# A ViT tower on one core: GpSimd instead of VectorE spreads the attention's keys over the heads

## Chip, cores, metric

One core of one Trainium2 chip. The metric is the device time of one execution in microseconds. Each time is that of the whole program: a two-dimensional Fourier transform of 192 image planes, a tokenizer, one attention layer and one expert layer. The engines are TensorE (PE in the rows), VectorE (DVE), ScalarE (ACT), GpSimd (POOL) and SyncE (SP).

## The reference

64 images of 3 channels become 17 tokens of 192 features each. The attention has 12 heads of 16 features, with low-rank projections. In short:

```
h   = tokens(x)                                  # [64, 17, 192], from the spectrum's magnitudes
q   = h @ V_Q @ U_Q + bias_q                     # k and v alike, rank 96
qm  = einsum('bhsd,dr->bhsr', split(q), M_U)
km  = einsum('rd,bhtd->bhrt', M_V, split(k))
a   = softmax(einsum('bhsr,bhrt->bhst', qm, km) / 4)
h   = layernorm(h + merge(einsum('bhst,bhtd->bhsd', a, split(v))))
h   = layernorm(h + experts(h))                  # 8 experts, the two best by router
```

All arithmetic is float32.

## The kernel before

The program has three phases with a barrier between them: `dft_phase`, `token_attention_phase` and `expert_phase`. The order of each engine's work is written out by hand, one block for each engine, and the blocks are tied by semaphores: each engine works through its own list in order, and a wait holds up everything behind it on that engine.

`token_attention_phase` first makes the tokens, two positions of all images at a time. GpSimd gathers spectrum rows (`gather`, L704), ScalarE sorts them by sign, TensorE multiplies them with the weights, and projections follow that leave the queries `qm` and the keys `k` in SBUF, 96 features (6 heads of 16) on the partitions and two halves of the features. The last VectorE step of this part is the copy of `qm` (L1040), which raises `qm_copied` to `PAIRS + 1`.

Then the attention stage runs over `GROUPS` = 8 groups g: four blocks of `GB` = 16 images, times two halves of the heads. Heads are not split by small matrix products. Instead the keys of an image are spread: the 17 keys are written once for each of the 6 heads of the half, and the rows that don't belong to the head are made zero by a mask (`of_head`). So one product of 96 rows gives the scores of 6 heads, 6 x 17 = 102 columns. The spread keys of a group are 16 images x 102 = 1632 elements on each of 96 partitions, in `k_heads`, which has two buffers (`g % 2`). What is done for one group:

- `spread_k(g)`: keys times mask into `k_heads` (L1051), which raises `k_spread`. From the third group on it waits on `score_mm` until the scores of group g - 2 are done, because it overwrites their buffer.
- `scores(g)` on TensorE (L832, 16 products, 32 records in the trace), needs `k_spread` and the end of the shift of the group before (one bank).
- `values(g)` on TensorE (L818): the value rows from `low_heads`, which ScalarE spreads (`spread_low`, L966, part of `last_mags` in the rows) once for each block of images.
- `less_top(g)` on VectorE: the maximum (L1061) and the shift (L1065); ScalarE takes the exponential.
- `value_rows(g)` on VectorE: four masked copies of the value rows (L1085).
- `weights(g)` on VectorE: sum (L1070), reciprocal (L1072) and multiplication (L1074), the last with both inputs in SBUF.
- `turned(g)` on TensorE (L844) transposes the weights, ScalarE copies them (L983), `weighted(g)` on TensorE (L857) multiplies with the values, `residual(g)` on VectorE adds the tokens (L1094); a layer norm follows for each block of images.

TensorE's order is scores(0), values(0), and then for each g: scores(g + 1), values(g + 1), turned(g), weighted(g - 1), and steps of the norm. VectorE's order for each g: residual(g - 2), norm steps, less_top(g + 1), value_rows(g + 1), spread_k(g + 2), weights(g + 1). ScalarE's: exp(g + 1), the copy of the transpose of g, and for even g the next `spread_low`. GpSimd has no work in the stage; its list goes from the last gather to the indirect transfers of the expert phase.

In the Fourier phase GpSimd adds two squares (`add`, L551, 98 partitions x 196 elements, both inputs and the output in SBUF), the only elementwise operation it has in this kernel, while VectorE runs its folds (L425 and L429, two inputs in SBUF).

Of the kernel before, what the change touches and what calls it, by code (L numbers as in the profile page):

```python
# [19 lines left out]
ALU = mybir.AluOpType  # L20
# [22 lines left out]
PAIRS = BINS // 2  # L43
# [6 lines left out]
EH = E // 2  # L50
S = BINS + 1
T = S * B
HEADS, HD, RANK, RM = 12, 16, 96, 64
HH = HEADS // 2
# [507 lines left out]
GB = 16  # L562
NBG = B // GB
GROUPS = 2 * NBG
# [19 lines left out]
def token_attention_phase(nc, d, scratch, weight, rows, ident, tables, last_mags, h1, logits):  # L584
# [11 lines left out]
    with ExitStack() as ctx:  # L596
# [15 lines left out]
        of_head = sb("of_head", [EH, HH])  # L612
# [5 lines left out]
        q = sb("q", [EH, 2, P])  # L618
        qm = sb("qm", [EH, 2, B * S + QP])
        k = sb("k", [EH, 2, B, S])  # L620
        k_rows = sb("k_heads", [P, 2 * GB * HS])
        k_heads = k_rows[0:EH].rearrange("p (g b h s) -> p g b h s", g=2, b=GB, h=HH)
# [31 lines left out]
        loads = [(code, "code"), (tok_bias, "tok_b"), (cls, "cls"), (down, "down"), (up, "up"),  # L654
                 (bias, "bias"), (m_u, "m_u"), (m_v, "m_v"), (of_head, "of_head"),
                 (feat_feat, "feat_feat"), (row_feat, "row_feat")]
# [5 lines left out]
        images = lambda bg: slice(bg * GB, (bg + 1) * GB)  # L662
# [11 lines left out]
        @block.sync  # L674
        def _(sp):
            for n, (vs, us) in enumerate(FLUSH_BLOCKS):
                power = power_block(scratch["power"], n)[IMAGES // STAGE - 1]
                sp.dma_start(power[0].rearrange("v u s i -> v u (s i)"),
                             last_mags[vs, us].rearrange("v u s i -> v u (s i)")).then_inc(block_out[n], 16)
                for sign in range(2):  # L680
                    sp.dma_start(power[1, :, :, sign], last_mags[vs, us, 1 - sign]).then_inc(block_out[n], 16)
                if n == 0:
                    for dst, src in loads:
                        sp.dma_start(dst[:], d[src]).then_inc(weights_in, 16)
            for f in range(2, MIXED):
                store_mixed(sp, f)
            for name, dst in tables.items():
                sp.dma_start(dst[:], d[name]).then_inc(tables_in, 16)
            sp.wait_ge(tables_in, 16 * len(tables))

        @block.gpsimd
        def _(pool):
# [10 lines left out]
            def gather(dst, column, signal, end):  # L703
                nc.gpsimd.indirect_dma_start(  # L704
                    dst, None, scratch["power"][0:end],
                    bass.IndirectOffsetOnAxis(ap=rows[:, column:column + 1], axis=0)).then_inc(signal, 16)

            known = 0
            for n in range(PAIRS * JP):
# [10 lines left out]
                for m in range(2):  # L720
                    gather(gathered[:, j, m], 2 * n + m, chunk_in[j], tile_end[n])

        @block.tensor
        def _(pe):
            def multiply(p, j, acc):
# [274 lines left out]
        def _(dve):  # L1000
            V_ = nc.vector
# [15 lines left out]
            for c in range(PAIRS + 1):  # L1017
                n = width(c)
                if c:
                    dve.wait_ge(turn_mm, c)  # L1020
                    for h in range(2):
                        o = offset[:, h, at(c)].rearrange("p (s o) -> p s o", o=1).to_broadcast([EH, 2, B])
# [18 lines left out]
                                         wide(bank[4][0:EH, h * P:h * P + n]))  # L1041
                ins.then_inc(qm_copied, 1)

            by_head = of_head[:].rearrange("p (o h q) -> p o h q", o=1, q=1).to_broadcast([EH, GB, HH, S])

            def spread_k(g):
                bg, h = divmod(g, 2)
                if g >= 2:
                    dve.wait_ge(score_mm, g - 1)
                v = k[:, h, images(bg)].rearrange("p b (o s) -> p b o s", o=1)  # L1050
                V_.tensor_tensor(k_heads[:, g % 2], v.to_broadcast([EH, GB, HH, S]), by_head, ALU.mult)\  # L1051
                    .then_inc(k_spread, 1)

            per_head = [P, GB // QI, HH, S]
            along = lambda a: a.rearrange("p c (h o) -> p c h o", o=1).to_broadcast(per_head)

            def less_top(g):

                dve.wait_ge(score_mm, g + 1)
                x = bank[2][:, 0:GB // QI * HS].rearrange("p (c h s) -> p c h s", c=GB // QI, h=HH)  # L1060
                V_.tensor_reduce(top[:, g], x, AXX, ALU.max).then_inc(top_done, 1)  # L1061
                dve.wait_ge(top_done, g + 1)
                if g >= 2:
                    dve.wait_ge(turned_mm, g - 1)
                V_.tensor_tensor(probs[:, g % 2], x, along(top[:, g]), ALU.subtract).then_inc(shifted, 1)  # L1065
# [41 lines left out]
            def variance(bg):  # L1107
                dve.wait_ge(var_mm, bg + 1)
                V_.tensor_scalar(rstd[:, bg], bank[7][0:EH, 0:GC], EPS, None, ALU.add).then_inc(var_read, 1)
# [9 lines left out]
                ins.then_inc(normed, 1)  # L1119

            dve.wait_ge(qm_copied, PAIRS + 1)
            spread_k(0)
            spread_k(1)
            less_top(0)
            value_rows(0)
            weights(0)
            for g in range(GROUPS + 3):
                if 2 <= g < GROUPS + 2:
                    residual(g - 2)
                if g >= 4 and g % 2 == 0:  # L1130
                    centre((g - 4) // 2)
                if g >= 5 and g % 2:
                    variance((g - 5) // 2)
                if g == GROUPS + 1:
                    norm(0)
                if g + 1 < GROUPS:
                    less_top(g + 1)
                    value_rows(g + 1)
                if g + 2 < GROUPS:
                    spread_k(g + 2)  # L1140
                if g + 1 < GROUPS:
                    weights(g + 1)
            for bg in range(1, NBG):
# [550 lines left out]
```

## Time and profile before

| | |
|---|---|
| runs of the kernel, device time | 1418.53, 1434.81, 1430.61 us; median 1430.61 us |
| the profiled execution | 1420.54 us, its span 1418.7 us |
| busy, share of the span: PE, DVE, ACT, POOL | 92%, 63%, 34%, 25% |
| TensorE's mean granted clock | 0.937 |
| attention stage, from the last `qm` copy to the last residual | 1122.7 to about 1214 us |
| GpSimd's busy time in the stage | 0 us |

The shares are means over phases with different limits. For one change in one stage the time lines and waits of that stage tell more: which engine waits, for whom, and what the releaser had been waiting for itself. A busy TensorE can still run at half its clock, so the clock column is read beside the busy time.

### The profile page before, as it was taken

How to read it: one execution, taken by the hardware profiler on the slowest of the kernel's cores; microseconds unless marked ns; L12 is line 12 of the kernel's file. 1: busy time of each engine (PE TensorE's matmuls, PEld its weight loads, DVE VectorE, ACT ScalarE, POOL GpSimd, SP SyncE). 2: the span in 40 equal slices, each digit the busy share in tenths (PEclk: the TensorE clock that was granted, in tenths of full speed). 3: DMA queues.
4: the chain of work that ended last, by engine and by line, in shares of the span. 5: the costliest groups of instructions: out<-in, count | busy, mean ns of one | idle time of the engine just before them, and what ended most of it. 6: DMA issues, size and time to landing. Idle time of an engine off the chain costs nothing. (4 is left out here: it accounts for less than half of the span.)

```text
span 1418.7 us, 53105 instructions
## 1 busy us (share of the span) xinstructions
PE 1303.4 (92%) x22347; PEld 1260.2 (89%) x22347; DVE 891.3 (63%) x1522; ACT 483.3 (34%) x1137; POOL 354.6 (25%) x396
## 2 busy tenths in 40 slices
PE   7899999999999999999999998279999899869993
PEld 6899999999999999999999998279999788759993
DVE  1488888888888888898888897001011485631114
ACT  1234333433333433343433334023343322213331
POOL 0012211121111112111221121167777100013331
PEclk9999999999999999999999999579999987559997
DMA  8577777898887899977898872795556100067882
GB/s 290 205 277 276 264 268 273 276 300 273 270 312 242 276 307 290 285 274 249 274 300 291 292 264 86 163 235 163 165 158 177 48 1 1 24 150 221 273 271 93
DMA packets 190008, 314.13 MB, mean 221 GB/s; under 512 B 138200, under 2 KB 147788, under 8 KB 165388
## 3 DMA queue, kind: packets, MB, share of 16 engines
q1 hardware_dynamic: 175820, 278.55, 60.4%
q0 software_dynamic: 12032, 34.62, 8.4%
q10 hardware_dynamic: 2112, 0.39, 0.1%
q8 instruction: 26, 0.43, 0.1%
q14 instruction: 18, 0.15, 0.0%
HBM read 277.33 MB, written 36.18 MB: 221 GB/s over the span
## 5 line engine op out<-in xcount | busy, mean ns | idle before, releaser
L368 PE MATMUL rows<-ktab,fold_y 128*64 128x98 f32 x12288 | 556.5, 247 | 3.4 <-DVE fold_y L429 3.4
L368 PEld LDWEIGHTS rows<-ktab,fold_y 128*64 128x64 f32 x12288 | 534.8, 136 | 4.3 <-issue 4.3
L551 POOL TENSOR_TENSOR power<-token_rows 98x196 f32<-98x196 f32 x192 | 163.7, 852 | 721.9 <-ACT token_rows L504 721.9
L406 PE MATMUL cols<-ktab,fold_x 128*64 128x98 f32 (+1 forms) x6144 | 298.3, 248 | 0.0
L406 PEld LDWEIGHTS cols<-ktab,fold_x 128*64 128x64 f32 (+1 forms) x6144 | 272.9, 124 | 12.6 <-issue 12.6
L425 DVE TENSOR_TENSOR fold_y<-image 128x1024 f32<-128x1024 f32 x192 | 233.4, 1216 | 32.7 <-DMA image<-in_x 32.6
L440 DVE TENSOR_TENSOR fold_x<-rows,high 128x392 f32<-128x392 f32 x384 | 199.3, 561 | 77.4 <-PE rows L368 71.6
L429 DVE TENSOR_TENSOR fold_y<-image 128x1024 f32<-128x1024 f32 x192 | 233.2, 1215 | 0.0
L496 ACT COPY second<-cols 98x196 f32<-98x196 f32 x192 | 62.0, 323 | 391.7 <-PE cols L406 391.6
L732 PE MATMUL bank<-weight,by_sign 128*128 128x192 f32 x864 | 168.6, 355 | 18.3 <-ACT by_sign L930 17.9
L732 PEld LDWEIGHTS bank<-weight,by_sign 128*128 128x128 f32 x864 | 162.1, 267 | 20.0 <-ACT by_sign L930 19.3
L704 POOL DMA_INDIRECT gathered<-power,rows x144 | 136.3, 947 | 64.9 <-issue 43.3
L504 ACT ACTIVATE token_rows<-token_rows 98x392 f32<-98x392 f32 x192 | 102.0, 531 | 116.3 <-DVE token_rows L451 116.3
L930 ACT COPY by_sign<-gathered 128x384 f32<-128x384 f32 x144 | 66.6, 509 | 150.6 <-DMA gathered<-power,rows 150.6
L488 ACT COPY high<-rows 128x392 f32<-128x392 f32 x192 | 90.2, 470 | 3.7 <-PE rows L368 3.7
L450 DVE TENSOR_TENSOR token_rows<-cols,second 98x196 f32<-98x196 f32 x192 | 68.4, 356 | 32.4 <-ACT second L496 32.4
L1437 ACT ACTIVATE hidden<-ebank,b_fc 128x128 f32<-128x128 f32 x144 | 42.5, 366 | 105.4 <-PE ebank L1385 105.4
L1385 PE MATMUL ebank<-features,w_fc 96*128 96x128 f32 x576 | 71.1, 282 | 2.5 <-DMA w_proj<-in_w_proj 1.3
L1385 PEld LDWEIGHTS ebank<-features,w_fc 96*128 96x128 f32 x576 | 69.7, 198 | 3.6 <-issue 3.6
L451 DVE TENSOR_TENSOR token_rows<-cols,second 98x196 f32<-98x196 f32 x192 | 67.4, 351 | 0.0
L1310 POOL DMA_INDIRECT slot_rows<-token_rows_dram,slot_token x24 | 23.2, 965 | 161.7 <-DVE slot_dest L1545 148.4
L1560 DVE COPY features<-ebank 96x256 f32<-96x256 f32 x24 | 10.1, 421 | 77.1 <-PE ebank L1372 77.1
(159 smaller groups left out, 895.7 us busy)
## 6 DMA issues: line engine op xcount, KB each, us to landing
image<-in_x SPq DMA_DIRECT2D x192, 1024.0 KB, 5.9
w_fc<-in_w_fc SPq DMA_DIRECT2D x24, 576.0 KB, 4.3
w_proj<-in_w_proj SPq DMA_DIRECT2D x24, 576.0 KB, 6.0
weight<-in_tok_w SPq DMA_DIRECT2D x12, 432.0 KB, 5.4
power<-mags SPq DMA_DIRECT2D x24, 147.0 KB
power<-last_mags SPq DMA_DIRECT2D x15, 220.5 KB
power<-mags SPq DMA_DIRECT2D x14, 220.5 KB
power<-mags SPq DMA_DIRECT2D x28, 110.2 KB
```

The lines of the kernel that those rows point to most:

```text
L368: mm = nc.tensor.matmul(parity(rows_ps[i][h][m:m + MH, j * U:(j + 1) * U], g), fold_y[:, i, 2 * g + a, q * P + m:q * P + m + MH], ktab[:, ...
L406: mm = nc.tensor.matmul(parity(cols_ps[slot][m:high, t * U:(t + 1) * U], g), fold_x[:, i, 2 * g + a, t * V + m:t * V + high], ktab[:, 2 * ...
L425: nc.vector.tensor_tensor(fold_y[:, i, 0:2], image[:, s, 0:2], image[:, s, 2:4], ALU.add)
L429: nc.vector.tensor_tensor(fold_y[:, i, 2:4], image[:, s, 0:2], image[:, s, 2:4], ALU.subtract)\
L440: ins = nc.vector.tensor_tensor(fold_x[:, i, 2 * k:2 * k + 2].rearrange("p a u -> p (a u)"), a, b, op)
L450: nc.vector.tensor_tensor(parts[:, i, 0], a, b, ALU.subtract)
L488: nc.scalar.copy(high[:, i], rows_ps[i][1][:, 0:2 * U]).then_inc(high_copied, 1)
L504: nc.scalar.activation(squares[:, i].rearrange("p w u -> p (w u)"), parts[:, i].rearrange("p w u -> p (w u)"), ACT.Square)\
L551: ins = nc.gpsimd.tensor_tensor(power2[:, i].rearrange("p (w v) -> p w v", w=2), squares[:, i, :, 0:V], squares[:, i, ::-1, V:U], ALU.add)
L704: nc.gpsimd.indirect_dma_start(dst, None, scratch["power"][0:end], bass.IndirectOffsetOnAxis(ap=rows[:, column:column + 1], axis=0)).then_ ...
L732: mm = nc.tensor.matmul(acc, by_channel[:, k, c], weight[:, 2 * j + k, c], start=j == 0 and k == 0 and c == 0, stop=j == JP - 1 and k == 1 ...
L1385: mm = nc.tensor.matmul(o, w_fc[:, i, h, f * P:(f + 1) * P], features[:, q, h], start=h == 0, stop=h == 1)
```

## The change

`spread_k` moves from VectorE's block to the end of GpSimd's. GpSimd now waits for the weights' load and for the last `qm` copy, and then runs the eight spreads one behind the other, each from the third on behind the scores of the group two before it. The instruction, its operands, its output and its semaphore are the same. VectorE's list loses the two spreads ahead of the first maximum and the six between `value_rows` and `weights`.

```diff
--- before.py
+++ after.py
@@ -720,6 +720,21 @@
                 for m in range(2):
                     gather(gathered[:, j, m], 2 * n + m, chunk_in[j], tile_end[n])
 
+            by_head = of_head[:].rearrange("p (o h q) -> p o h q", o=1, q=1).to_broadcast([EH, GB, HH, S])
+
+            def spread_k(g):
+                bg, h = divmod(g, 2)
+                if g >= 2:
+                    pool.wait_ge(score_mm, g - 1)
+                v = k[:, h, images(bg)].rearrange("p b (o s) -> p b o s", o=1)
+                nc.gpsimd.tensor_tensor(k_heads[:, g % 2], v.to_broadcast([EH, GB, HH, S]), by_head, ALU.mult)\
+                    .then_inc(k_spread, 1)
+
+            pool.wait_ge(weights_in, 16 * len(loads))
+            pool.wait_ge(qm_copied, PAIRS + 1)
+            for g in range(GROUPS):
+                spread_k(g)
+
         @block.tensor
         def _(pe):
             def multiply(p, j, acc):
@@ -1041,16 +1056,6 @@
                                          wide(bank[4][0:EH, h * P:h * P + n]))
                 ins.then_inc(qm_copied, 1)
 
-            by_head = of_head[:].rearrange("p (o h q) -> p o h q", o=1, q=1).to_broadcast([EH, GB, HH, S])
-
-            def spread_k(g):
-                bg, h = divmod(g, 2)
-                if g >= 2:
-                    dve.wait_ge(score_mm, g - 1)
-                v = k[:, h, images(bg)].rearrange("p b (o s) -> p b o s", o=1)
-                V_.tensor_tensor(k_heads[:, g % 2], v.to_broadcast([EH, GB, HH, S]), by_head, ALU.mult)\
-                    .then_inc(k_spread, 1)
-
             per_head = [P, GB // QI, HH, S]
             along = lambda a: a.rearrange("p c (h o) -> p c h o", o=1).to_broadcast(per_head)
 
@@ -1119,8 +1124,6 @@
                 ins.then_inc(normed, 1)
 
             dve.wait_ge(qm_copied, PAIRS + 1)
-            spread_k(0)
-            spread_k(1)
             less_top(0)
             value_rows(0)
             weights(0)
@@ -1136,8 +1139,6 @@
                 if g + 1 < GROUPS:
                     less_top(g + 1)
                     value_rows(g + 1)
-                if g + 2 < GROUPS:
-                    spread_k(g + 2)
                 if g + 1 < GROUPS:
                     weights(g + 1)
             for bg in range(1, NBG):
```

Where the stage starts, VectorE's list reads so before (`qm` are the queries, `k_heads` the spread keys, `top` the maxima, `head_probs` the scores on their way to weights, `last_mags` here the value rows):

```order
L1034 TENSOR_SCALAR k<-bank,bias 96x2x64
L1040 COPY qm<-bank 96x2x64 x2
L1051 TENSOR_TENSOR k_heads<-k,of_head 96x1632 x2
L1061 TENSOR_REDUCE top<-bank 128x24
L1065 TENSOR_TENSOR head_probs<-bank,top 128x408
L1085 TENSOR_TENSOR last_mags<-bank,row_feat 102x384 x4
```

and so with the change (its lines are numbered 15 higher down to here):

```order
L1049 TENSOR_SCALAR k<-bank,bias 96x2x64
L1055 COPY qm<-bank 96x2x64 x2
L1066 TENSOR_REDUCE top<-bank 128x24
L1070 TENSOR_TENSOR head_probs<-bank,top 128x408
L1090 TENSOR_TENSOR last_mags<-bank,row_feat 102x384 x4
```

The two spreads are gone from between the last copy of the queries and the first maximum.

Inside the loop, VectorE's list for one group before:

```order
L1061 TENSOR_REDUCE top<-bank 128x24
L1065 TENSOR_TENSOR head_probs<-bank,top 128x408
L1085 TENSOR_TENSOR last_mags<-bank,row_feat 102x384 x4
L1051 TENSOR_TENSOR k_heads<-k,of_head 96x1632
L1070 TENSOR_REDUCE total<-head_probs 128x24
L1072 RECIPROCAL total<-total 128x24
L1074 TENSOR_TENSOR head_probs<-head_probs,total 128x408
L1094 SCALAR_TENSOR_TENSOR tokens<-bank,bias,tokens 96x16x17
```

and with the change:

```order
L1066 TENSOR_REDUCE top<-bank 128x24
L1070 TENSOR_TENSOR head_probs<-bank,top 128x408
L1090 TENSOR_TENSOR last_mags<-bank,row_feat 102x384 x4
L1075 TENSOR_REDUCE total<-head_probs 128x24
L1077 RECIPROCAL total<-total 128x24
L1079 TENSOR_TENSOR head_probs<-head_probs,total 128x408
L1099 SCALAR_TENSOR_TENSOR tokens<-bank,bias,tokens 96x16x17
```

The value rows are now followed at once by the sum of the weights. GpSimd's list, from its last gathers to the first transfers of the expert phase, with the change:

```order
L704 DMA k_heads<-power,rows 128x384 x2
L704 DMA gathered<-power,rows 128x384 x32
L730 TENSOR_TENSOR k_heads<-k,of_head 96x1632 x8
L596 UNCONDITIONAL_BRANCH
L1305 UNCONDITIONAL_BRANCH
L1311 DMA slot_rows<-token_rows_dram,slot_token 128x192 x5
```

All eight spreads stand behind the gathers, as one run of instructions; before, the row of L730 is not there.

## Rows read from the trace of the kernel before

**Rows 1.** The stage's stretches: length, busy us (instructions) of each engine, granted clock, DMA.

```profile
1122.70:1216.00 93.30, 85.52 (x729) 74.91 (x730) 61.85 (x98) 23.22 (x30) 0.00 (x0) 0.76 0.00 1
1144.00:1164.00 20.00, 19.85 (x224) 18.54 (x223) 18.85 (x29) 5.81 (x6) 0.00 (x0) 1.00 0.00 1
1166.00:1170.00 4.00, 4.00 (x17) 3.63 (x14) 2.28 (x4) 0.54 (x1) 0.00 (x0) 0.50 0.01 4
```

**Rows 2.** Waits in 1122 to 1216 us: us in total, times, longest.

```profile
PE bank L832 <- DVE k_heads L1051: 4.2, 2, 2.7
...
PE bank L876 <- ACT sq L919: 1.6, 1, 1.6
...
PE bank L818 <- ACT last_mags L966: 1.3, 2, 1.2
...
PE bank L818 <- DVE last_mags L1085: 0.7, 1, 0.7
```

**Rows 3.** Time line of PE, 1121 to 1141 us: start, us, what, [idle <-releaser].

```profile
1121.38 0.68 PE L779 MATMUL bank<-q,mixer 96*96 96x128 f32 x4 [1.31 <-DVE k L1034]
1124.73 1.59 PE L832 MATMUL bank<-k_heads,qm 96*32 96x102 f32 x32 [2.67 <-DVE k_heads L1051]
...
1131.02 0.91 PE L832 MATMUL bank<-k_heads,qm 96*32 96x102 f32 x32
...
1134.75 0.90 PE L818 MATMUL bank<-up,last_mags 96*102 96x192 f32 x4 [0.70 <-DVE last_mags L1085]
1135.48 1.04 PE L844 MATMUL bank<-ident,head_probs 128*102 128x128 f32 x8
1138.05 0.91 PE L832 MATMUL bank<-k_heads,qm 96*32 96x102 f32 x32 [1.53 <-DVE k_heads L1051]
1140.14 4.53 PE L818 MATMUL bank<-up,last_mags 96*102 96x192 f32 x16 [1.18 <-ACT last_mags L966]
```

**Rows 4.** The same view of PE, a group at full clock, values at half clock.

```profile
1148.13 0.91 PE L832 MATMUL bank<-k_heads,qm 96*32 96x102 f32 x32
1148.96 2.85 PE L818 MATMUL bank<-up,last_mags 96*102 96x192 f32 x16
...
1155.27 0.91 PE L832 MATMUL bank<-k_heads,qm 96*32 96x102 f32 x32
...
1166.03 5.42 PE L818 MATMUL bank<-up,last_mags 96*102 96x192 f32 x16
```

**Rows 5.** Time line of DVE in the stage.

```profile
1122.73 3.62 DVE L1051 TENSOR_TENSOR k_heads<-k,of_head 96x1632 f32<-96x1632 f32 x2
1126.38 0.58 DVE L1061 TENSOR_REDUCE top<-bank 128x24 f32<-128x408 f32 x1
...
1132.54 0.58 DVE L1074 TENSOR_TENSOR head_probs<-head_probs,total 128x408 f32<-128x408 f32 x1
...
1150.22 2.19 DVE L1085 TENSOR_TENSOR last_mags<-bank,row_feat 102x384 f32<-102x384 f32 x4
1152.32 1.84 DVE L1051 TENSOR_TENSOR k_heads<-k,of_head 96x1632 f32<-96x1632 f32 x1
...
1155.03 0.58 DVE L1074 TENSOR_TENSOR head_probs<-head_probs,total 128x408 f32<-128x408 f32 x1
```

**Rows 6.** Time line of ACT in the stage.

```profile
1136.56 0.59 ACT L983 COPY head_probs_t<-bank 102x512 f32<-102x512 f32 x1 [1.75 <-PE bank L844]
1137.04 3.05 ACT L966 COPY last_mags<-low_v 96x1632 f32<-96x1632 f32 x1
```

**Rows 7.** POOL's addition (min/median/max ns); one beside DVE's L429; its last gather.

```profile
L551 POOL TENSOR_TENSOR power<-token_rows x192: 528/878/884, 59.0 to 885.5; 98x196 f32<-98x196 f32 x192
...
869.38 1.22 DVE L429 TENSOR_TENSOR fold_y<-image 128x1024 f32<-128x1024 f32 x1
...
870.10 0.88 POOL L551 TENSOR_TENSOR power<-token_rows 98x196 f32<-98x196 f32 x1 [3.18 <-ACT token_rows L504]
...
1107.51 0.95 POOL L704 DMA_INDIRECT gathered<-power,rows  x1 [0.30 <-issue]
```

## Prediction

> **What bounds the kernel now.** I read the view of the stretches first, then the waits, then the time lines of TensorE, VectorE, ScalarE and GpSimd in the attention stage, since the change touches nothing else. The stage runs from 1122.7 us (the last keys and queries are there) to about 1216 us. TensorE is busy for 85.52 of its 93.30 us, VectorE for 61.85, GpSimd for nothing, and TensorE's mean granted clock is 0.76 of full [rows 1]. So TensorE is the first suspect, and the reader should look for the places where it stands still for VectorE. There are few. In the whole stage TensorE waits 4.2 us in two places for the spread keys, 1.6 us once and 1.3 us twice for ScalarE, and 0.7 us once for VectorE's masked value rows [rows 2].
>
> The two waits for keys differ in kind. The first stands at the stage's start: the last step of the phase before ends on TensorE at 1122.06 us and the first scores begin at 1124.73 us, behind the first spread of VectorE, which runs from 1122.73 us for 1.84 us (the row shows both, 3.62 us; a single one is 1.84 us) [rows 3, 5]. Nothing runs beside it that TensorE could do: the scores and the values stand in a fixed order in its queue. The second is that of group 2: the transpose of group 0 ends at 1135.48 + 1.04 = 1136.52 us, the scores of group 2 start at 1138.05 us [rows 3]. Right behind them the values of group 2 (L818) wait again, until 1140.14 us, for ScalarE's spread of the low-rank values: a copy of 0.59 us that starts with the end of the transpose, and then L966, 3.05 us, to 1140.09 us [rows 3, 6]. So the time of the values' start, 1140.14 us, follows from the transpose through ScalarE; the scores could be done anywhere between 1136.52 and 1140.14 us and nothing would move.
>
> From 1140 us on TensorE runs almost without a gap. In the stretch of full clock from 1144 to 1164 us it is busy 19.85 of 20 us, and VectorE 18.85 of 20 [rows 1]. They look equally loaded there, and one has to be told from the other. One group takes TensorE 1155.27 - 1148.13 = 7.14 us. All that TensorE waits for VectorE in these groups, 4.2 + 0.7 us, lies in the three places before 1140 us (2.67, 0.70 and 1.53 us) [rows 2, 3]; from there to the last norm steps the view of the waits has no row in which VectorE holds it. So TensorE sets this pace and VectorE follows with almost nothing to spare. At the lower clock the distance is plain: from 1166 to 1170 us the grant is 0.50, 1.2 of 2.4 GHz, VectorE is busy for 2.28 of 4 us [rows 1], and the 16 records of a value step take 5.42 us instead of 2.85 us [rows 4].
>
> **The change part by part.** It takes eight spreads from VectorE, 8 x 1.84 = 14.7 us of its time [rows 5], and gives them to GpSimd. GpSimd is free: its last gather begins at 1107.51 us and takes 0.95 us, and nothing of its own follows before the expert phase [rows 7]. The new waits stand ahead of nothing but the spreads themselves. On VectorE no wait is added.
>
> *The price on GpSimd.* The trace has no such multiplication there, only an addition of two inputs with 196 elements a partition (L551). Alone it takes 528 ns, beside certain VectorE work 878 ns [rows 7]. The contended one tells more: VectorE's L429 reads two inputs in SBUF and ends at 869.38 + 1.22 = 870.60 us; the GpSimd addition, begun at 870.10 us, ends at 870.98 us, 0.38 us behind it [rows 7]. I read this as: some 0.15 us of the 0.528 us is a start, and 0.38 us the 196 elements, 1.94 ns each. For 1632 elements this gives 0.15 + 3.17 = 3.3 us, and I take 3.4 us. From below: were GpSimd as fast per element as VectorE (1.84 us for 1632), the start alone would differ, about 2.0 us. From above, without any start cost: 0.528 x 1632/196 = 4.4 us; by the contended median, 0.878 x 1632/196 = 7.3 us. I keep 3.4 because beside the spreads VectorE has only one short operation with two inputs in SBUF (L1074, 0.58 us), so they mostly run alone, and keep 2.0 and 4.4 for the range, with 7.3 as the outer end.
>
> The Trainium skill says in GPSIMD Engine Reference, section 3.1, that an elementwise operation of two inputs is about twice as slow on GpSimd as on VectorE, 4497 ns for 2048 elements. An estimate from that page for 1632 elements is 3.6 us, which would put 0.2 us on the sum below. Its 2.2 ns an element stand against the 1.94 ns of the rows above, so that the two nearly agree; no row here shows the page's size.
>
> *The start.* VectorE's last copy ends at 1122.70 us. GpSimd gets the signal some 0.15 us later (TensorE starts 0.16 us behind the end of VectorE's first spread: 1124.57 to 1124.73 us [rows 3, 5]), spreads the first keys until 1122.85 + 3.4 = 1126.25 us, and the scores start at 1126.4 us in place of 1124.73 us: **+1.7 us**. At 2.0 us a spread it is +0.3, at 4.4 us +2.7 us. VectorE's first maximum, at 1126.38 us now [rows 5], waits for these scores and moves by the same. The second spread ends at 1129.65 us; its scores, now at 1131.02 us [rows 3], are due at 1132.7 us, since the values of group 0 stand before them. The third ends at 1133.05 us and is due at 1138.2 us. From there GpSimd is ahead of TensorE: 3.4 us of work in a group of 7.14 us.
>
> *The wait for the third keys.* It goes: the scores of group 2 follow the transpose at once. But as worked out, this frees 1.53 us that the wait for ScalarE behind it takes over: the values of group 2 start 3.6 us behind the end of the transpose, as now. Gain **0**, and the 1.7 us of the start pass through, because the transpose of group 0 itself hangs on the values of groups 0 and 1 and on VectorE's steps behind them.
>
> *The spreads between the softmax steps.* Six times VectorE reaches its sum, reciprocal and multiplication (L1070 to L1074) 1.8 us earlier. The transpose that reads them stands behind the scores and values of the next group on TensorE, which sets the pace: in the full-clock group L1074 ends at 1155.61 us [rows 5] and TensorE comes to the transpose only after its scores from 1155.27 us and another 2.85 us of values. Gain **0**. The cover is TensorE's own work; were VectorE the pace instead, each would be worth up to 1.8 us (first rival).
>
> The sum: +1.7 + 0 + 0 = +1.7 us. The profiled execution took 1420.5 us with a span of 1418.7 us, so a like one would take 1422.2 us. The three runs shown go from 1418.5 to 1434.8 us, with a median of 1430.6 us, and the profiled one lies at their lower end. On the median the forecast is **1432.3 us**.
>
> **The rivals.**
> *VectorE was the pace.* For it: 18.85 of 20 us busy in the full-clock stretch, and the wait of 1.53 us. Against it: TensorE's value step runs at its own rate there. If it were so, the three full-clock groups would give 1.77 us each, 5.3 us, and with the wait and the start 1.7 - 1.5 - 5.3 = -5.1 us: 1425.5 us. All eight spreads together are 14.7 us, just 1%, so that this cannot make the kernel faster by over 1%, save by the scatter of runs.
>
> *GpSimd becomes the pace* (the slower side). The spread repeats a row of 17 keys for six heads and reads the mask with a step of zero; the trace has nothing of the kind on GpSimd. The spreads run one behind the other, so that the scores of group 4 can't start before 1122.85 + 5 P us, where they stand at 1155.27 us now [rows 4]. With P = 7.3 us the second keys decide, 1137.6 against 1131.02 us: +6.6 us, 1437.2 us. The loss is over 1% (14.3 us) when 1123.0 + 5 P passes 1169.6 us, P = 9.3 us or more, nearly three times my price: 1445 us and above.
>
> *GpSimd holds VectorE up.* The trace shows that GpSimd waits for a VectorE operation with two inputs in SBUF, not that the reverse happens. The one at risk is L1074 of group 0, now at 1132.54 us [rows 5], then at 1134.2 us; the third spread ends at 1133.05 us, 1.2 us before it. With spreads of 4.4 us it would run until 1136.05 us, and VectorE, the value rows behind it and then TensorE would wait some 1 to 2 us more: +2.7 + 1.5, 1434.8 us. Later spreads start behind the scores of a group and are over long before L1074. The Trainium skill's page SBUF — State Buffer, section Who interferes with whom, states the lock in both directions: whichever starts first keeps the shared pair and the other is fully blocked. By that rule alone the collision at group 0 costs what is said here if the spread is slow, and nothing if it takes 3.4 us; the 0.38 us above agree with one of the directions.
>
> *TensorE's clock falls elsewhere.* In the stage the mean grant is 0.76, with 1.00 in one stretch and 0.50 in another [rows 1]. With 1.7 us more of idle time at the start and other gaps behind it, a value group may run at the other level: 5.42 against 2.85 us for the whole group, 2.6 us at most for one. I count one such shift either way as part of the forecast's spread, not as a direction.
>
> **How the numbers follow.** The forecast, with +0.3 to +2.7 us and a clock shift of 2.6 us either way, gets 0.72; VectorE as the pace 0.12; a spread of 4.4 to 9.3 us or the collision (+3 to +14 us) 0.11; GpSimd as the pace with over 1% 0.05. The range is made mostly by the runs themselves: the median before may stand for anything between 1418.5 and 1434.8 us. From 1418.5 + 0.3 to 1434.8 + 2.7 + 2.6 gives 1418.8 to 1440.1 us; I take 1419 to 1440 us, which holds the first three cases nearly whole. About 1% is what a measurement of this kernel can tell from no change. No mechanism reaches 1% faster; I leave 0.06 for the scatter of the medians. Slower by over 1% gets 0.05 for GpSimd as the pace and 0.03 for scatter. The rest, 0.86, is no change.
>
> **What the profile after would show.** Right: eight GpSimd operations of about 3.4 us, the first at 1122.85 us of a like time line; the first scores some 4.3 us behind the end of the phase before instead of 2.7 us; one wait of TensorE for keys, not two; a wait for L966 that has grown to about 2.7 us; VectorE's busy time down by about 14.7 us and its idle time up by the same; TensorE's groups still 7.1 us long at full clock. Wrong: a spread of 5 us or more; TensorE waiting for keys at group 3 or later; an L1074 far longer than 0.58 us or late without a releaser (the collision); full-clock groups of less than 7 us (VectorE was the pace).

## The result

The changed kernel is slower: a median of 1436.9 us over 20 runs against 1422.0 us of 20 runs of the kernel before, ratio 1.0071 with a 95% interval of 1.0041 to 1.0101. Taken again later, beside 29 runs of the kernel before on one chip, it was 1435.5 against 1425.4 us, ratio 1.0041 (0.9999 to 1.0083). By these ratios the loss is some 6 to 10 us, and the forecast of 1.7 us had the sign and too small a size. The ratios leave out runs that lie over 1.5% above the fastest of their kernel, which is why they can differ from what the medians of all runs give (14.9 and 10.1 us here).

One thing has to be said before any number is read. The runs of every version fall into two clusters, which the mean granted clock of TensorE over the whole run tells apart, with some in between (20 of the 116 runs named next have a clock from 0.929 to 0.933). I count a run as upper from 0.934 on. Of 116 runs of the kernel before, taken beside the experiments below, 67 are upper, with a median of 1420.6 us, and 49 lower, with 1433.3 us. The changed kernel has 8 of 32 upper, with 1423.7 us, and 24 lower, with 1438.5 us. Its loss therefore has two parts: some 3 to 5 us inside each cluster, and more runs in the lower one, which is some 13 to 15 us longer.

The profiled execution of the changed kernel took 1426.2 us with a span of 1424.4 us and a mean clock of 0.937; it is an upper one, like that of before (1420.5 and 1418.7 us, 0.937). The view of the stretches of the changed kernel, the whole stage and a piece of it, with the columns of [rows 1]:

```profile
1122.12:1222.80 100.68, 89.66 (x729) 78.25 (x730) 50.96 (x90) 23.04 (x30) 23.96 (x8) 0.72 0.00 1
1132.00:1144.00 12.00, 7.34 (x90) 6.24 (x88) 9.85 (x15) 3.42 (x3) 4.48 (x2) 0.86 0.00 0
```

The first stretch ends as far behind the last residual as that of before (2.3 us), and is 100.7 us long instead of 93.3 us. VectorE's busy time fell from 61.85 to 50.96 us although one of its operations has grown, GpSimd works 23.96 us, eight spreads of 3.0 us, and TensorE has 11.0 us of idle time instead of 7.8 [rows 1]. The waits of TensorE in the changed kernel (L847 are the scores, L833 the values, L891 a norm step):

```profile
PE bank L847 <- POOL k_heads L730: 3.9, 1, 3.9
...
PE bank L833 <- DVE last_mags L1090: 3.1, 1, 3.1
...
PE bank L833 <- ACT last_mags L981: 2.3, 1, 2.3
PE bank L891 <- ACT sq L934: 1.6, 1, 1.6
```

As forecast, TensorE waits for keys once instead of twice, 3.9 us at the start. Not as forecast, it waits 3.1 us for VectorE's masked value rows, where it was 0.7 us [rows 2]. The time line of TensorE shows where:

```profile
1125.41 1.59 PE L847 MATMUL bank<-k_heads,qm 96*32 96x102 f32 x32 [3.93 <-POOL k_heads L730]
1126.93 5.24 PE L833 MATMUL bank<-up,last_mags 96*102 96x192 f32 x16
1132.09 0.91 PE L847 MATMUL bank<-k_heads,qm 96*32 96x102 f32 x32
...
1138.18 1.19 PE L833 MATMUL bank<-up,last_mags 96*102 96x192 f32 x4 [3.06 <-DVE last_mags L1090]
1139.17 1.91 PE L859 MATMUL bank<-ident,head_probs 128*102 128x128 f32 x8
1141.01 1.39 PE L847 MATMUL bank<-k_heads,qm 96*32 96x102 f32 x32
1144.67 4.53 PE L833 MATMUL bank<-up,last_mags 96*102 96x192 f32 x16 [2.27 <-ACT last_mags L981]
...
1152.65 0.91 PE L847 MATMUL bank<-k_heads,qm 96*32 96x102 f32 x32
...
1159.79 0.91 PE L847 MATMUL bank<-k_heads,qm 96*32 96x102 f32 x32
```

To compare with [rows 3] I count from the end of the last copy of the queries, 1122.70 us before and 1122.12 us after. The first scores start at 2.03 us before and 3.29 us after; the scores of group 1 at 8.32 and 9.97; the transpose of group 0 at 12.78 and 17.05; the values of group 2 at 17.44 and 22.55; the scores of groups 3 and 4 at 25.43 and 30.53, and at 32.57 and 37.67 us. So 5.1 us are lost by the transpose and the values behind it, and from there the full-clock groups are 7.14 us long in both, 1152.65 to 1159.79 us here. Towards the end the clock takes another course and 2 us more are lost; the span as a whole is 5.7 us longer. The reason for the 3.06 us ahead of 1138.18 us stands on VectorE:

```profile
1127.12 0.58 DVE L1066 TENSOR_REDUCE top<-bank 128x24 f32<-128x408 f32 x1 [5.00 <-PE bank L847]
...
1133.62 2.94 DVE L1079 TENSOR_TENSOR head_probs<-head_probs,total 128x408 f32<-128x408 f32 x1
1136.48 0.57 DVE L1066 TENSOR_REDUCE top<-bank 128x24 f32<-128x408 f32 x1
```

and beside it on GpSimd (the first row holds three spreads):

```profile
1122.27 8.93 POOL L730 TENSOR_TENSOR k_heads<-k,of_head 96x1632 f32<-96x1632 f32 x3 [14.57 <-DVE qm L1055]
1133.11 3.00 POOL L730 TENSOR_TENSOR k_heads<-k,of_head 96x1632 f32<-96x1632 f32 x1 [1.92 <-PE bank L847]
1142.52 3.01 POOL L730 TENSOR_TENSOR k_heads<-k,of_head 96x1632 f32<-96x1632 f32 x1 [6.41 <-PE bank L847]
```

L1079, which is L1074 of before, takes 2.94 us instead of 0.58 us [rows 5]. It starts at 1133.62 us, half a microsecond behind the spread of group 3 (1133.11 us), and ends 0.45 us behind that spread's end at 1136.11 us. Both its inputs lie in SBUF, as do the spread's. The maxima, the shift and the value rows of group 1 stand behind it in VectorE's list, and TensorE's last value products wait for those. It happens once: of the eight multiplications the other seven take 0.58 us.

### The profile page after: what moved, and what is told of

It reads as the page before. It is cut to its first block and busy times, and to the rows that moved or that the text cites. A ratio compares the mean times of both kernels' runs of the same rounds, so it can differ in the third digit from the quotient of the medians.

```text
span 1424.4 us, 53107 instructions
## 1 busy us (share of the span) xinstructions
PE 1305.3 (92%) x22347; PEld 1260.2 (88%) x22347; DVE 879.8 (62%) x1514; ACT 483.0 (34%) x1137; POOL 379.3 (27%) x404
## 5 line engine op out<-in xcount | busy, mean ns | idle before, releaser
L429 DVE TENSOR_TENSOR fold_y<-image 128x1024 f32<-128x1024 f32 x192 | 233.0, 1213 | 0.0
L1561 DVE COPY features<-ebank 96x256 f32<-96x256 f32 x24 | 10.1, 421 | 76.2 <-PE ebank L1373 76.2
L512 ACT ACTIVATE last_mags<-power 98x196 f32 (+1 forms) x96 | 54.4, 566 | 4.0 <-POOL power L551 4.0
```

What stands on the lines that cost most here:

```text
L429: nc.vector.tensor_tensor(fold_y[:, i, 2:4], image[:, s, 0:2], image[:, s, 2:4], ALU.subtract)\
```

## The experiments

The edits of the first four are shown against the changed kernel, those of the later ones against the kernel that they start from; semaphore declarations and moved definitions are left out. In all of them I read three marks, counted from the end of the last copy of the queries: the first scores (2.03 us before, 3.29 us with the change), the scores of group 3 (25.43 and 30.53 us), and the longest L1074 (0.58 and 2.94 us). The profile catches one run only, so the clusters are counted from all timed runs.

### Each part of the change alone

**start_only**: GpSimd spreads groups 0 and 1, VectorE the others at their old place.

```diff
 # GpSimd
-            for g in range(GROUPS):
+            for g in range(2):
                 spread_k(g)
 # VectorE, between value_rows and weights
+                if g + 2 < GROUPS:
+                    spread_k(g + 2)
```

> GpSimd spreads only groups 0 and 1, VectorE the other six at their old place. Measure: from the end of the last copy of the queries to the first scores (2.0 us before, 3.3 us with the change) and to the scores of group 3 (25.4 and 30.5 us). Theory 'two separate costs' (the slower first spread, and one VectorE multiplication held for 2.4 us by the spread of group 3): first scores at 3.3 us, no multiplication L1074 over 0.6 us, scores of group 3 at 26.7 us, ratio to the kernel before 1.001. Rival 'one cost' (all of the loss follows from the late start, through the granted clock): scores of group 3 at 30 us as with the whole change, ratio 1.004 or more.

Measured: first scores 3.29 us, no L1074 over 0.58 us, but the scores of group 3 at 31.62 us; median 1436.7 us against 1428.4 us, ratio 1.0024 (0.9978 to 1.0070). Its profile is of the lower cluster (clock 0.921), so the mark of group 3 can't be held against the 26.7 us; 2 of 12 runs are upper, against 16 of 35 of the kernel before on the same chip.

**rest_only**: VectorE spreads groups 0 and 1, GpSimd the others.

```diff
 # GpSimd
-            for g in range(GROUPS):
+            pool.wait_ge(k_spread, 2)
+            for g in range(2, GROUPS):
                 spread_k(g)
 # VectorE, ahead of less_top(0)
+            spread_k(0)
+            spread_k(1)
```

> VectorE spreads groups 0 and 1 as before, GpSimd the other six. Theory 'two separate costs': first scores at 2.0 us behind the last copy, the multiplication of group 0 takes about 2.9 us instead of 0.58 us since GpSimd begins the spread of group 3 just before it, scores of group 3 at 27.8 us (25.4 before), ratio 1.002. Rival 'one cost': no long multiplication or one without effect, scores of group 3 at 25.4 us, ratio 1.000.

Measured: first scores 2.03 us and the long multiplication again, in the time line of VectorE

```profile
1128.30 2.94 DVE L1090 TENSOR_TENSOR head_probs<-head_probs,total 128x408 f32<-128x408 f32 x1
```

and the spread that it meets, in that of GpSimd:

```profile
1127.80 3.00 POOL L730 TENSOR_TENSOR k_heads<-k,of_head 96x1632 f32<-96x1632 f32 x1 [2.27 <-PE bank L848]
```

The spread begins first, by half a microsecond, and VectorE's operation is 2.36 us longer than it is alone. Scores of group 3 at 30.67 us in a profile of the lower cluster (0.926), so that mark is again no answer. Upper are 6 of 12 runs, with 1423.0 us, where the kernel before has 1419.5 us on the same chip; the median is 1428.0 us, ratio 0.9992 (0.9954 to 1.0029).

### Without the collision

**later**: the whole change, with the spreads from group 3 on held back until the weights of three groups before are done.

```diff
                 if g >= 2:
                     pool.wait_ge(score_mm, g - 1)
+                if g >= 3:
+                    pool.wait_ge(weights_done, g - 2)
```

> The whole change, but GpSimd waits with the spread of group g (g at least 3) until VectorE has finished the weights of group g - 3. Theory 'two separate costs': the multiplication of group 0 is back at 0.58 us, first scores at 3.3 us, scores of group 3 at 26.7 us instead of 30.5 us, ratio 1.001 to 1.002. Rival 'one cost': scores of group 3 still at 29 us or more.

Measured: L1074 back at 0.58 us, first scores 3.28 us; but the scores of group 3 at 31.04 us, median 1436.8 us, ratio 1.0063 (1.0021 to 1.0106), 2 of 12 runs upper. By the numbers I had set, that is the rival's outcome, although this profile too is of the lower cluster (0.924), in which the mark of group 3 says little. The collision was gone and the kernel no faster: taken alone, it does not explain the measured loss.

**rest_later**: rest_only with the same wait.

> VectorE spreads groups 0 and 1, GpSimd the other six, each from group 3 on behind the weights of group g - 3. Theory 'two separate costs', with TensorE as the pace: neither cost, and no gain from VectorE's six freed spreads either: first scores at 2.0 us, scores of group 3 at 25.4 us, ratio 1.000. Rival 'VectorE was the pace': scores of group 3 at 23 us or less and full-clock groups under 7 us, ratio 0.996.

Measured: first scores 2.04 us, scores of group 3 at 25.44 us, every L1074 0.58 us, median 1420.8 us, ratio 0.9970 (0.9930 to 1.0010), 8 of 12 runs upper. Its profile is an upper one and its clock rises and falls in the stage where it does before, so its time line can be laid on [rows 3, 4]. TensorE:

```profile
1120.24 1.59 PE L850 MATMUL bank<-k_heads,qm 96*32 96x102 f32 x32 [2.68 <-DVE k_heads L1069]
...
1131.05 1.04 PE L862 MATMUL bank<-ident,head_probs 128*102 128x128 f32 x8
1132.02 0.91 PE L850 MATMUL bank<-k_heads,qm 96*32 96x102 f32 x32
1135.66 4.53 PE L836 MATMUL bank<-up,last_mags 96*102 96x192 f32 x16 [2.74 <-ACT last_mags L984]
...
1143.64 0.91 PE L850 MATMUL bank<-k_heads,qm 96*32 96x102 f32 x32
...
1150.79 0.91 PE L850 MATMUL bank<-k_heads,qm 96*32 96x102 f32 x32
```

The last copy ends at 1118.20 us. The scores of group 2 follow the transpose at once, at 13.82 us instead of 15.35 us: the old wait of 1.53 us is gone. The values behind them start at 17.46 us, before 17.44 us: the wait for ScalarE has taken it all. The groups are 7.15 us long (1143.64 to 1150.79 us), before 7.14 us. So six spreads taken from VectorE, 11 us of its time, give nothing in the trace; TensorE is the pace. (The 0.3% of the ratio is within its interval.)

rest_only and rest_later differ by nothing but the added wait, and so by the collision, and ran on one chip. Their upper runs have medians of 1423.0 us (6 runs) and 1419.2 us (8 runs), 3.8 us apart; by the whole runs' medians it is 1428.0 and 1420.8 us.

### The clock

Why is `later` in the lower cluster so often? Its profile is of that cluster, and shows what the cluster is. The stretches of the kernel before, first the 34 us behind the last copy, then 34 us from 1130 us on, some 8 to 42 us behind it:

```profile
1122.70:1156.70 34.00, 28.40 (x314) 25.96 (x315) 29.04 (x44) 10.69 (x10) 0.00 (x0) 0.85 0.01 1
1130.00:1164.00 34.00, 30.44 (x330) 27.71 (x328) 29.73 (x48) 10.43 (x10) 0.00 (x0) 0.94 0.00 1
```

The same view of `later`, at the distance of the second row:

```profile
1132.00:1166.00 34.00, 31.25 (x248) 28.43 (x251) 18.04 (x35) 8.44 (x8) 10.31 (x4) 0.65 0.00 1
```

Over the same distance the granted clock is 0.94 in the one and 0.65 in the other. TensorE is busy for 31 of 34 us in `later`, more than before, and does less work: 248 products and not 330. Its time line there:

```profile
1146.08 5.45 PE L835 MATMUL bank<-up,last_mags 96*102 96x192 f32 x16 [2.75 <-ACT last_mags L983]
...
1155.27 1.51 PE L849 MATMUL bank<-k_heads,qm 96*32 96x102 f32 x32
...
1165.73 1.59 PE L849 MATMUL bank<-k_heads,qm 96*32 96x102 f32 x32
```

A group takes 10.46 us (1155.27 to 1165.73 us) where the upper cluster has 7.14 us. Each value step runs at 1.2 GHz, 5.45 us, while the weighted sums behind it run at full clock; in finer stretches the clock rises and falls once a group and never holds for two. From the last copy to VectorE's addition of the router's bias the stage takes 107.8 us in the profile of before and 122.8 to 126.1 us in the seven profiles of the lower cluster, 15 to 18 us more, which is more than the whole distance between the clusters. So the clusters are two courses of the clock in this one stage.

One program was caught in both courses: the changed kernel, upper in the profile above and lower in that of after_again (clock 0.929). In both, the first scores start at 3.29 us and the values of group 2 at 22.5 us (22.55 and 22.50), with no mark between them over 0.5 us apart. That value step takes 4.53 us in the one and 5.44 us in the other, and from there they part:

```profile
1144.40 5.44 PE L833 MATMUL bank<-up,last_mags 96*102 96x192 f32 x16 [2.69 <-ACT last_mags L981]
...
1154.00 1.11 PE L847 MATMUL bank<-k_heads,qm 96*32 96x102 f32 x32
...
1164.45 1.30 PE L847 MATMUL bank<-k_heads,qm 96*32 96x102 f32 x32
```

The scores of group 3 stand at 32.10 instead of 30.53 us, the group behind them takes 10.45 instead of 7.14 us, and the stage 126.1 instead of 115.2 us. The value step of group 2 takes 5.44 or 5.45 us in all seven lower profiles, and 4.53 us in the four upper ones without added products.

**late_before**: no GpSimd, but one spread of VectorE done twice, so that the scores start late.

```diff
+            V_.tensor_tensor(k_heads[:, 0], k[:, 0, images(0)].rearrange("p b (o s) -> p b o s", o=1)
+                             .to_broadcast([EH, GB, HH, S]), by_head, ALU.mult).then_inc(delayed, 1)
+            dve.wait_ge(delayed, 1)
             spread_k(0)
             spread_k(1)
```

> The kernel before, with one VectorE spread of group 0 done twice, so that the scores start some 1.9 us later, with GpSimd idle. So far the runs fall into two clusters, by the mean granted clock of the whole run: at 0.934 and more (median 1419.5 us, 16 of 35 runs of the kernel before) and below it (1433.3 us). Where the first spread was on GpSimd, 10 of 44 runs were in the upper one, where it was on VectorE 22 of 47 and more. Theory 'late start': TensorE's longer idle time ahead of the scores makes the low clock likelier, whoever causes it: 2 to 4 of 12 runs at 0.934 or more, median 1436 us. Rival 'GpSimd itself' (its work beside the others, or chance): half of the runs, and a median that is the 1.9 us later, 1430 us.

Measured: first scores 3.92 us, 6 of 12 upper, median 1427.2 against 1425.0 us, ratio 1.0023 (0.9987 to 1.0059). In its profile, an upper one, the first scores are 1.9 us later and the marks behind them 2.1 to 2.2 us: a late start passes through undiminished. The share went the rival's way.

**late_match** and **late_match_again**: the same with 10 of the 16 images, so that the start is as late as with the change.

> As late_before, but with a smaller extra operation on VectorE (10 of the 16 images), so that the first scores start 3.3 us behind the last copy of the queries, as with the changed kernel. GpSimd is idle. Late_before had half of its runs at 0.934 or more, which spoke for the rival. Theory 'late start by 1.3 us, whoever causes it': 2 to 4 of 12 runs at a granted clock of 0.934 or more, median 1436 us. Rival 'not the late start by itself': half of the runs or more, median 1427 us or less.

> late_match once more. In its profile TensorE's first three score steps begin at 3.29, 10.18 and 19.56 us behind the last copy, to the hundredth as in start_only, but 6 of its 12 runs had a granted clock of 0.934 or more, against 4 of 24 runs of start_only and 14 of 68 of all kernels whose first spread is on GpSimd. If the late start by itself lowers the share and 6 of 12 was chance: 4 of 12 or fewer here, median 1434 us or more. If it takes GpSimd's work for that: half or more again, median 1429 us or less.

Measured: 6 and 4 of 12 upper, medians 1428.7 and 1432.0 us, ratios 0.9997 (0.9957 to 1.0037) and 1.0047 (1.0008 to 1.0087). The first has the share of 'not the late start by itself' and a median 1.7 us above its bound, the repeat the share of 'the late start by itself' and a median 2 us below its bound, so the two decide nothing. The kernels before beside them had 15 of 29 and 14 of 17 upper, on different chips. In one profile each, both lower, TensorE's scores of groups 0 to 2 in late_match

```profile
1125.67 1.59 PE L832 MATMUL bank<-k_heads,qm 96*32 96x102 f32 x32 [3.92 <-DVE k_heads L1051]
...
1132.56 1.59 PE L832 MATMUL bank<-k_heads,qm 96*32 96x102 f32 x32
...
1141.94 0.91 PE L832 MATMUL bank<-k_heads,qm 96*32 96x102 f32 x32 [1.33 <-DVE k_heads L1051]
```

and in start_only

```profile
1131.51 1.59 PE L847 MATMUL bank<-k_heads,qm 96*32 96x102 f32 x32 [3.93 <-POOL k_heads L730]
...
1138.40 1.59 PE L847 MATMUL bank<-k_heads,qm 96*32 96x102 f32 x32
...
1147.78 0.91 PE L847 MATMUL bank<-k_heads,qm 96*32 96x102 f32 x32 [0.91 <-DVE k_heads L1066]
```

lie 6.89 and 16.27 us apart in both. The first three score steps are the same to the hundredth; only the engine that made the keys differs.

**start_only_again** and **after_again**:

> start_only once more (GpSimd spreads groups 0 and 1 only), on the same chip as late_match and with the same scores at 3.3 us. If its 2 of 12 runs at 0.934 or more were chance, half of them are there now and the median is 1427 us or less; if not, 4 of 12 or fewer and 1434 us or more.

> The changed kernel once more, beside the two others. If the loss is a cost of about 5 us and a lower share of runs at 0.934 or more (6 of 20 at first): 4 of 12 or fewer, median 1436 us, the two clusters at 1424 and 1438 us. If the share was chance: half of the runs and a median near 1428 us.

Measured: 2 of 12 and 2 of 12 upper, medians 1435.7 and 1435.5 us, ratios 1.0025 (0.9980 to 1.0070) and 1.0041 (0.9999 to 1.0083). The low share came again: 8 of 32 runs of the changed kernel in all, which chance alone hardly gives beside 67 of 116.

### Work for TensorE in its waits

Three kernels give TensorE products that nobody reads, with the identity as weights and up to 512 columns of the tokenizer's weights as data, into a bank that is free then.

```diff
 # TensorE
             up_both(PAIRS, False)
+            fill(512)
             mix(PAIRS, False)
+            fill(512, 512, 256)          # fill_later: 512, 512, 512
 # in the loop, g == 1
+                        fill(512, 256)   # ahead of the scores, fill_before only
                     scores(g + 1)
+                        fill(512)        # ahead of the values; the other two: 512, 512
                     values(g + 1)
```

**fill_before** does this to the kernel before, **fill_later** to `later`, **fill_rest_later** to `rest_later`.

> The kernel before, with matrix products whose result nobody reads in TensorE's waits: 512 columns ahead of the last step for the queries, 1280 ahead of the first scores, and 1280 around the scores of group 2, up to the values. Theory 'the granted clock follows TensorE's idle time at the start': it stays at 2.4 GHz longer, nearly all runs at 0.934 or more, median 1419 us or less, ratio 0.99. Rival 'the clock is a matter of chance': half of the runs, ratio 1.000 or, where the products outlast a wait, 1.002.

> The changed kernel without the held multiplication ('later'), with such products in its waits: 512 columns ahead of the last step for the queries, 1536 ahead of the first scores, 1024 ahead of the values of group 2. Theory 'the rest of the loss is the clock': most runs at 0.934 or more instead of 2 of 12, median 1421 us. Rival: the share stays at a fifth, median 1437 us.

> 'rest_later' (spreads 0 and 1 on VectorE, the rest on GpSimd, none of them beside the first multiplication) with such products: 512, 1280, and 1024 columns ahead of the values of group 2. Both theories together give the best time here: no start cost, no held multiplication, full clock: median 1417 us, ratio 0.988. Rival 'chance': as rest_later, 1421 us.

Measured, beside 35 runs of the kernel before with 1425.0 us: 1421.1 us, ratio 0.9971 (0.9945 to 0.9997), 11 of 13 upper; 1420.9 us, 0.9991 (0.9964 to 1.0019), 11 of 12 upper; 1420.1 us, 0.9984 (0.9951 to 1.0016), 10 of 12 upper. Together 32 of 37, where the kernel before had 22 of 35 on that chip. The shares came as the theory said. The times did so for fill_later alone; the ratios of 0.99 and 0.988 that I expected of the other two did not come. The upper runs of fill_before have a median of 1420.9 us, those of the kernel before 1421.1 us, so that what is gained is the share, and 11 of 13 against 22 of 35 taken alone could be chance. The clock of fill_before in the 34 us behind the last copy of the queries:

```profile
1118.87:1152.87 34.00, 31.98 (x356) 27.59 (x354) 32.25 (x50) 11.77 (x12) 0.00 (x0) 1.00 0.01 1
```

The clock doesn't fall at all there; in the same stretch of the kernel before, the first of its two rows above, the grant is 0.85. In TensorE's time line L806 are the added products:

```profile
1118.06 2.31 PE L806 MATMUL bank<-weight,ident 128*128 128x512 f32 x6
1120.90 0.91 PE L839 MATMUL bank<-k_heads,qm 96*32 96x102 f32 x32 [0.53 <-DVE k_heads L1062]
...
1130.32 1.46 PE L806 MATMUL bank<-weight,ident 128*128 128x512 f32 x4
...
1132.86 1.12 PE L806 MATMUL bank<-weight,ident 128*128 128x512 f32 x2
1134.14 2.85 PE L825 MATMUL bank<-up,last_mags 96*102 96x192 f32 x16 [0.16 <-ACT last_mags L977]
```

They fit into the waits, of which 0.53, 0.24 and 0.16 us are left, the first scores start at 2.03 us as before, the scores of group 3 at 21.57 us and not 25.43 us. `later` gains most, 1436.8 to 1420.9 us (on two chips), and its first scores still start at 3.29 us: with the clock held, a start 1.3 us late is lost among differences of a microsecond between the medians. In fill_later VectorE's multiplication is once more too long,

```profile
1131.16 1.10 DVE L1092 TENSOR_TENSOR head_probs<-head_probs,total 128x408 f32<-128x408 f32 x1
```

since the faster values bring it forward into the spread of group 2, which that version doesn't hold back: GpSimd's first three spreads end at 1131.81 us, and the multiplication 0.45 us behind them.

The best version of these is fill_before, without GpSimd, 0.3% below the kernel before by an interval that just leaves out 1. The three medians are too near each other to rank, and no run says what the same products would do in other waits.

## Why the prediction was right or wrong

**The pace: right.** TensorE sets it. The wait for the third keys went, and ScalarE's wait took it over, as worked out. rest_later shows both, 17.46 against 17.44 us, and groups of 7.15 against 7.14 us. Six spreads less on VectorE are worth nothing there; the two at the start only move the wait for keys to GpSimd.

**The price on GpSimd: right.** 3.00 us measured against 3.4 us, inside 2.0 to 4.4. There is no sign that reading the mask with a step of zero costs anything.

**The start: right in kind, a little too large.** +1.26 us instead of +1.7: the spread is 3.00 - 1.84 = 1.16 us longer, and the signals take 0.1 us. late_before shows that such a delay passes through.

**The collision: named as a rival, and the sum left it out by a wrong step.** I held L1074 of group 0 only against the third spread (group 2), and wrote that later spreads start behind the scores of a group and are over long before L1074. For group 3 that is false. VectorE's list has the weights of group 0 behind the value rows of group 0. The last of those waits for the last value products of group 0, and on TensorE the scores of group 1, whose end releases the spread of group 3, follow these products at once. So the two starts hang on neighbouring TensorE steps, and met half a microsecond apart. By rows that I had, scores of group 1 end at 1131.93 us and L1074 starts at 1132.54 us [rows 3, 5]: the collision could have been read off at any price of the spread above 0.6 us. It costs 2.36 us on VectorE, and TensorE's wait for value rows rose by the same, from 0.70 to 3.06 us. rest_later against rest_only shows it in the timed runs. In the profile of the changed kernel the two costs, 1.26 and 2.36 us, are 3.6 of the 5.1 us. The other 1.5 us are three steps of TensorE at the lower clock: the values of group 0 take 5.24 us where before it was

```profile
1126.25 4.83 PE L818 MATMUL bank<-up,last_mags 96*102 96x192 f32 x16
```

the last value products of group 1 take 1.19 instead of 0.90 us, and the transpose of group 0 1.91 instead of 1.04 us. The transpose follows the 3.06 us in which TensorE stands still for the held multiplication, and in rest_only, which has that wait and no late start, it takes 1.91 us as well; in rest_later, without the wait, 1.04 us. So part of the 1.5 us comes with the collision. No run separates them further.

**The direction of the Trainium skill's rule.** The Trainium skill's page SBUF — State Buffer, section Who interferes with whom, says that the one which starts first keeps the shared pair and the other is blocked. Both directions are now in traces: [rows 7] for GpSimd behind VectorE, the 2.94 us for VectorE behind GpSimd. I had the rule, and applied it to the wrong spread.

**The clock: wrong.** This is the term that the sum put at nothing. I took it as a spread of 2.6 us either way, "not as a direction". It has one. Upper are 67 of 116 runs of the kernel before and 8 of 32 with the change; at 13 to 15 us between the clusters this third of the runs is worth about 4 to 5 us of the mean, as much as the two costs. The 20 runs of each kernel that were taken together say the same: 12 of the kernel before lie below 1425 us and 8 above 1430 us, with the change 6 lie below 1427 us. That the clock makes the clusters, and that work for TensorE in its waits moves runs to the upper one, is shown by the profiles and the fill kernels, by fill_later most plainly (11 of 12 upper, `later` 2 of 12, though on another chip). What in the change lowers the share is shown only in part. It goes with GpSimd making the first keys: all five timings of such kernels without added products together have 14 of 68 upper. A start made late on VectorE has 16 of 36, against 51 of 81 of the kernels before beside them, so lateness may be part of it. Collision without lateness (rest_only) has 6 of 12. Why the same first score steps of TensorE end in the lower cluster more often when GpSimd made the keys stays open: the count on the one chip that had both is 4 of 24 (start_only and the changed kernel) against 6 of 12 (late_match), which chance could still do, and chips differ (16 of 35 upper on one, 14 of 17 on another).

**The level.** The three runs shown held both clusters, 1418.5 us of the upper and 1430.6 and 1434.8 us of the lower. A median of three there is a draw, and 1430.6 us stood 8.6 us above the median of all 20. 1432.3 us came within 5 us of 1436.9 us by that draw as much as by the argument.

## What to carry to other kernels

Before work is handed to an engine that stands idle, look at which operations of the old engine read two inputs in SBUF, and lay each of their starts against each start of the new work, one by one: two steps that hang on the same event of a third engine, or on neighbouring ones, can collide even if the new work is short. Where one engine sets the pace, freeing another gives nothing, and a wait that goes may only show the one behind it. Where timed runs fall into clusters, find the stretch in which their profiles differ before explaining a shift of the median; here unread products in TensorE's waits gained a little (0.3%), and moving 14.7 us of work off VectorE cost 0.4 to 0.7%.

## What the runs showed of the hardware

VectorE's multiplication of two inputs in SBUF, begun 0.5 us into a GpSimd operation that reads SBUF, took 2.94 us instead of 0.58 us and ended 0.45 us behind it, in three profiles. In a fourth (fill_later) it began 0.65 us ahead of the end of such an operation, took 1.10 us and ended 0.45 us behind it. VectorE's operations with one input in PSUM and one in SBUF kept their 0.56 us beside the same spreads.

The granted clock can settle into a cycle with the program: in the lower cluster it rose and fell once in each group of about 10.5 us, with TensorE busy for 31 of 34 us. In the upper profiles of the kernel before and of the changed kernel it held 2.4 GHz for some 20 us on end, through groups of 7.1 us. The same program was seen in both courses: the marks agree within 0.5 us up to the value step of group 2, 22.5 us into the stage, and the stage ends 10.9 us apart.
